# Graph-attention layer in float32: maxima's transfers on another queue, first and last attention batch with written-out orders

## The chip, the cores and the metric

One core of a Trainium2 chip. The metric is the time of one execution on the device in microseconds (us). Before the change it is 2007.66 us, the median of three runs (2001.81 to 2012.01). The engines are TensorE (PE in the rows: matrix products), VectorE (DVE), ScalarE (ACT), GpSimd (POOL) and SyncE (SP, which only issues DMA transfers here). DMA transfers are issued by an engine into its queue and land later.

## The reference

The layer takes x (16 batches of 512 tokens by 384) and adj (16 by 512 by 512, added to the scores). 8 heads of 48 columns:

```
q = split_heads(x @ wq + bq); k = split_heads(x @ wk + bk); v = split_heads(x @ wv + bv)
scores = einsum('bhqd,bhkd->bhqk', q, k) * 48**-0.5 + adj[:, None]
attn = softmax(scores, axis=-1)
ctx = einsum('bhij,bhjd->bhid', attn, v).transpose(0, 2, 1, 3).reshape(b, n, d)
h = rmsnorm(x + ctx @ wo + bo, alpha1, gamma1)
y = rmsnorm(h + silu(h @ w1 + b1) @ w2 + b2, alpha2, gamma2)      # w1: 384 x 1536
out = layernorm(x + y)
```

with rmsnorm(x, alpha, gamma) = alpha * x * rsqrt(mean(x*x) + 1e-6) + gamma. All of it is float32.

## The kernel before

To keep float32's accuracy each operand of a matrix product is split in two parts, high and low, which TensorE reads in a format of fewer bits. A projection is three passes (high by high, low by high, high by low). So each split operand costs an instruction for its high part (mostly ScalarE) and one for its low part (VectorE or GpSimd).

The kernel has two phases. The attention phase (lines 310 to 1366) goes through the 16 batches, the feed-forward phase (from 1368) again through all of them. Between them the context of each batch lies in DRAM (ctx_dram).

**One attention batch.** For each of 8 heads and each of 4 tiles of 128 tokens:

- row_scores (L1176): one matmul, queries in rows, into one of two PSUM banks ps_r. VectorE adds adj and takes the row's maximum (row_maximum, L966), giving neg_max. A row score waits until the maximum two earlier is done.
- After the fourth tile the 512 maxima of the head are sent by a DMA of 2 KB into row 96 of q_rows (relay_maximum, L485 to L489, the DMA on L488, in SP's queue). This is the relay. Row 96 of the keys holds ones, so that the next product subtracts the maximum by itself.
- column_scores (L1186 with 97 rows, L1188): keys in rows, two matmuls into one of four banks ps_c. The first tile of a head waits for the relay. VectorE adds adj transposed (add_adj, L978), ScalarE takes the exponent (L801) and its high part (L808), GpSimd the low part p_lo (L663).
- attend (L1203): two matmuls for each tile, p_hi and p_lo, into a bank ps_g. ScalarE copies the result (stage_context, L190), SP stores it (L195).

Beside these stand the projections q and k in three parts each (nine matmuls a part, L1150) and v in four (nine each). The rows of q and k go out to DRAM (qk_dram, L470) and come back in another arrangement (load_rows, L482), in three groups of heads (0 and 1; 2 to 4; 5 to 7). Batch 0 takes its first group's rows from on-chip memory by ten short transfers (stack_first, L463), all counted in one semaphore per kind.

**The order** is written out by hand for each engine: a function batch(b) on each lists what it does for batch b, including the start of batch b + 1 (its heads 0 and 1 get row scores at the end of batch b). TensorE and ScalarE loop over batches 1 to 14, SP, VectorE and GpSimd peel off one or two more. first and last switch parts off in batch 0 and batch 15. The two ps_g banks are shared by a fixed sequence of uses, SHARED_USES. Every engine works strictly in its order, and a wait on one instruction holds up all behind it. That holds for SP too: when a relay waits for its maximum, the loads and stores behind it wait as well.

**The last batch** (15) has no next batch to prepare. In its place stand the first batch's output projection (wo, L285), its first norm (first_power and add_gamma on GpSimd, L262 to L276), the transposes of the result (L296), and the split of W1 into high and low parts in six pieces (split_w1, L235 to L239), all on GpSimd: three of them inside the attention, three at the start of the feed-forward phase (L237 with adj_s as the raw buffer). GpSimd also adds and scales the context of batch 0 (divide_context, L214 and L219) and adds bo (L244), in batch 14.

## Time and profile before

| what | value |
|---|---|
| time, median of three runs | 2007.66 us |
| the profiled execution's own time | 2008.74 us |
| its span (first to last instruction) | 2007.0 us |
| mean granted TensorE clock | 0.967 of full speed |
| busy: TensorE / VectorE / ScalarE / GpSimd | 1892.8 / 1356.4 / 1123.1 / 1334.9 us |
| prologue and batch 0 | 0 to 108.66 us |
| batches 1 to 13 | 108.66 to 925.58 us |
| batch 14, batch 15 | to 994.30, to 1081.11 us |
| first feed-forward batch, to its down projection | to 1122.04 us |

A batch is counted from its first column score to the next batch's. In the rows, a tile's name before the arrow is what is written, those behind it are what is read; "97*128 97x512" are the shapes, x2 two instructions run together. A bracket says how long the engine stood idle before the instruction and what ended it. SPq and POOLq are those engines' sequencers. The granted clock has two levels, 1.2 and 2.4 GHz; 1.00 is the upper one, and a mean between shows for what share each held.

### The profile page before, as it was taken

Reading aid. Unit: us, or ns where it says so; the run is one execution under the profiler, and the core shown is the slowest. Engines: PE = TensorE matmul, PEld = TensorE weight load, DVE = VectorE, ACT = ScalarE, POOL = GpSimd, SP = SyncE. Lnnn points to the kernel's source line nnn. Section 1 sums busy time; section 2 is a strip of 40 time slices with the busy share of each in tenths; the row PEclk is TensorE's granted clock in tenths of the full one; section 3 lists DMA queues with packets and bytes.
Section 4 is the critical chain, followed back from the end, with each engine's and each line's share of the span. In section 5 each row is a group of like instructions: output and inputs, shape, how many; then the busy total and the mean of one; then the engine's idle time right before and its main releaser. Section 6 shows DMA issues by size and latency. Waiting matters only on the chain. (4 is left out here: it accounts for less than half of the span.)

```text
span 2007.0 us, 35573 instructions
## 1 busy us (share of the span) xinstructions
PE 1892.8 (94%) x8800; PEld 1639.8 (82%) x8800; DVE 1356.4 (68%) x2584; ACT 1123.1 (56%) x2101; POOL 1334.9 (67%) x1310
## 2 busy tenths in 40 slices
PE   5899999999999999999887899999999999999998
PEld 4677778777787777877665899999999999999997
DVE  4777768777787777877666665656665656566645
ACT  1777777776777767777556344344433443444433
POOL 1876677776777657767768776666676766666743
PEclk8999999999999999999888999999999999999999
DMA  6667865678655776577724222222211222222011
GB/s 206 176 171 199 230 179 163 177 193 231 191 158 163 199 218 184 169 197 211 205 64 142 75 79 83 84 84 84 83 53 42 77 80 84 84 84 84 16 40 40
DMA packets 167511, 264.89 MB, mean 132 GB/s; under 512 B 31024, under 2 KB 60208, under 8 KB 167472
## 3 DMA queue, kind: packets, MB, share of 16 engines
q1 hardware_dynamic: 167472, 264.44, 45.0%
q8 instruction: 16, 0.26, 0.0%
q14 instruction: 23, 0.19, 0.0%
HBM read 170.86 MB, written 92.27 MB: 131 GB/s over the span
## 5 line engine op out<-in xcount | busy, mean ns | idle before, releaser
L663 POOL TENSOR_TENSOR p_lo<-probs,p_hi 128x512 fp32r<-128x512 f32 x512 | 649.7, 1297 | 307.4 <-ACT p_hi L808 265.9
L966 DVE CUSTOM_DVE_ANT_0 row_logits<-ps_r,adj_s 128x512 f32<-128x512 f32 x512 | 352.5, 688 | 202.1 <-PE ps_r L1176 156.3
L801 ACT ACTIVATE probs<-probs 128x512 f32<-128x512 f32 x512 | 306.3, 623 | 138.2 <-DVE probs L978 138.0
L978 DVE TENSOR_TENSOR probs<-ps_c,adjT_s 128x512 f32<-128x512 f32 x512 | 340.5, 684 | 36.7 <-issue 17.8
L808 ACT ACTIVATE p_hi<-probs 128x512 fp32r<-128x512 f32 x512 | 307.3, 622 | 2.1
L1709 DVE TENSOR_TENSOR h_lo<-hidden,h_hi 128x512 fp32r<-128x512 f32 x192 | 174.3, 910 | 169.2 <-ACT h_hi L1613 169.1
L1186 PE MATMUL ps_c<-q_rows,k_rows 97*128 97x512 f32 x512 | 217.0, 424 | 55.0 <-DMA q_rows<-neg_max 54.7
L1820 PE MATMUL ps_y<-w_hi,h_hi 128*128 128x384 f32 x768 | 257.9, 336 | 0.0
L1820 PE MATMUL ps_y<-w_hi,h_lo 128*128 128x384 f32 x768 | 256.8, 334 | 0.0
L1820 PE MATMUL ps_y<-w_lo,h_hi 128*128 128x384 f32 x768 | 256.8, 334 | 0.0
L1203 PE MATMUL ps_g<-p_hi,v_s 128*112 128x512 f32 x512 | 210.2, 410 | 19.9 <-POOL p_lo L663 18.8
L1774 PE MATMUL ps_h<-in_hi,weights_hi 128*128 128x512 f32 x576 | 225.8, 392 | 0.5 <-PEq L313 0.5
L1774 PE MATMUL ps_h<-in_hi,weights_lo 128*128 128x512 f32 x576 | 225.2, 391 | 0.0
L1774 PE MATMUL ps_h<-in_lo,weights_hi 128*128 128x512 f32 x576 | 224.3, 389 | 0.0
L1188 PE MATMUL ps_c<-q_rows,k_rows 96*128 96x512 f32 x512 | 214.7, 419 | 0.0
L1176 PE MATMUL ps_r<-k_rows,q_rows 96*128 96x512 f32 x512 | 203.8, 429 | 10.6 <-DMA q_rows<-weights_lo 6.7
L1605 ACT ACTIVATE hidden<-ps_h,b_c 128x512 f32<-128x512 f32 x192 | 131.9, 687 | 145.7 <-PE ps_h L1774 145.5
L1203 PE MATMUL ps_g<-p_lo,v_s 128*112 128x512 f32 x512 | 208.1, 406 | 0.0
L1591 ACT ACTIVATE squares<-y 128x384 bf16<-128x384 f32 x64 | 33.5, 524 | 290.9 <-DVE y L1656 290.9
L1176 PEld LDWEIGHTS ps_r<-k_rows,q_rows 96*128 96x128 f32 x512 | 154.2, 311 | 41.6 <-DVE neg_max L966 13.9
L1186 PEld LDWEIGHTS ps_c<-q_rows,k_rows 97*128 97x128 f32 x512 | 102.4, 200 | 87.6 <-issue 36.1
L1820 PEld LDWEIGHTS ps_y<-w_lo,h_hi 128*128 128x128 f32 x768 | 144.2, 188 | 0.0
(118 smaller groups left out, 3825.5 us busy)
## 6 DMA issues: line engine op xcount, KB each, us to landing
ctx_dram<-ctx_stage SPq DMA_DIRECT2D x128, 224.0 KB, 3.0
k_rows<-qk_dram SPq DMA_DIRECT2D x96, 288.0 KB, 6.0
ctx_raw<-ctx_dram SPq DMA_DIRECT2D x15, 1792.0 KB, 7.8
qk_dram<-weights_hi SPq DMA_DIRECT2D x47, 512.0 KB, 2.8
qk_dram<-weights_lo SPq DMA_DIRECT2D x47, 512.0 KB, 3.8
q_rows<-qk_dram SPq DMA_DIRECT2D x64, 288.0 KB, 4.4
adj_s<-in_adj SPq DMA_DIRECT2D x64, 256.0 KB, 5.6
adjT_s<-in_adjT SPq DMA_DIRECT2D x64, 256.0 KB, 4.7
```

The source lines that it names most:

```text
L663: pool.tensor_tensor(p_lo[:, h % 2, kt, :], probs[:, h % 2, kt, :], p_hi[:, h % 2, kt, :].bitcast(FP32), ALU.subtract).then_inc(p_lo_done, 1)
L801: nc.scalar.activation(probs[:, h % 2, kt, :], probs[:, h % 2, kt, :], ACT.Exp).then_inc(exp_done, 1)
L808: nc.scalar.activation(p_hi[:, h % 2, kt, :], probs[:, h % 2, kt, :], ACT.Copy).then_inc(p_hi_done, 1)
L966: nc.vector.tensor_tensor_reduce(out=row_logits[:, :], in0=ps_r[qt % 2][:, :], in1=adj_s[:, qt, :], scale=-1.0, scalar=BIG, op0=ALU.add, o ...
L978: nc.vector.tensor_tensor(probs[:, h % 2, kt, :], ps_c[kt][:, :], adjT_s[:, kt, :], ALU.add).then_inc(logits_ready, 1)
L1176: nc.tensor.matmul(ps_r[qt % 2][:, :], lhsT=q_rows[0:PAIR, h, qt:N:TT], rhs=k1_rows[0:PAIR, h, :], start=True, stop=True).then_inc(rows_re ...
L1186: nc.tensor.matmul(ps_c[kt][:, :], lhsT=k1_rows[0:MAX_ROW + 1, h, toks], rhs=q_rows[0:MAX_ROW + 1, h, :], start=True, stop=False)
L1188: nc.tensor.matmul(ps_c[kt][:, :], lhsT=k2_rows[0:PAIR, h, toks], rhs=q_rows[0:PAIR, h, :], start=False, stop=True).then_inc(columns_ready, 1)
L1203: last = nc.tensor.matmul(out, lhsT=v_s[:, kt, h, :], rhs=p[:, h % 2, kt, :], start=(kt == 0 and part == 0), stop=(kt == TT - 1 and part = ...
L1709: nc.vector.tensor_tensor(h_lo[:, j, :], hidden[:, j % BUFS, :], h_hi[:, j, :].bitcast(FP32), ALU.subtract).then_inc(h_lo_done, 1)
L1774: last = nc.tensor.matmul(out_ps, lhsT=lhsT, rhs=rhs, start=(n == 0), stop=(n == 3 * len(pairs) - 1))
L1820: end = nc.tensor.matmul(ps_y[t % 2][:, 0:D], lhsT=lhsT, rhs=rhs, start=(n == 0), stop=(n == 3 * JT - 1))
```

## The change

1. **The relays** leave SP's queue. ScalarE waits for the maxima and issues them into its own DMA queue, eight in a batch, each at a written place among its exponents and high parts.
2. **The steady batch** has a new order on TensorE, VectorE, ScalarE, GpSimd and SP. In SHARED_USES k1 stands ahead of pv4.
3. **Batch 0 and the prologue** have an order of their own on every engine. Projection k1 comes before the first row score. Each head of the first group has its own semaphore (first_stacked), so head 0 waits for five transfers, not ten. Loads are re-ordered; only adjT's first tile is loaded ahead of the stacking. The row of ones is set by GpSimd, after its split of wk.
4. **Batch 15** has an order of its own. Eight of the 32 p_lo go to VectorE (VECTOR_LOWS). Of W1's six pieces ScalarE makes the high part and GpSimd the low part, all inside the attention; their raw data go to w1_raw, to the free context pieces of ctx_raw and to adj_s. Of the first norm VectorE takes the mean square and gamma, GpSimd keeps the power. The transposes come after the first tile of the last head's attend. The second context is loaded after the last W1 piece.
5. **Context of batch 0**: GpSimd adds it in batch 13, scales it in batch 14 and adds bo in batch 15.

SP's queue in the loop, at the loads of the next batch's second group of heads (q_rows and k_rows from qk_dram), before:

```order
L482 ISA
L482 DMA k_rows<-qk_dram 48x3x512 x2
L482 ISA
L482 DMA k_rows<-qk_dram 48x3x512
L118 ISA
L488 DMA q_rows<-neg_max 1x128x4
L194 REGISTER_ALU
L195 ISA
L195 DMA ctx_dram<-ctx_stage 112x512
```

and after:

```order
L490 ISA
L490 DMA k_rows<-qk_dram 48x3x512 x2
L490 ISA
L490 DMA k_rows<-qk_dram 48x3x512
L461 DMA adjT_s<-in_adjT 128x512
L461 ISA
```

The relay of the next batch's head 0 (L488) with its wait (L118) stood between the loads of k_rows and those of adjT; now nothing stands between them.

ScalarE's queue at the end of the loop, after (L843 the exponents, L850 the high parts), with the two relays of the next batch's heads 0 and 1:

```order
L118 ISA
L861 DMA q_rows<-neg_max 1x128x4
L118 REGISTER_ALU
L843 ACTIVATE probs<-probs 128x512
L850 ACTIVATE p_hi<-probs 128x512 x2
L118 REGISTER_ALU
L843 ACTIVATE probs<-probs 128x512 x2
L850 ACTIVATE p_hi<-probs 128x512 x2
L806 REGISTER_ALU
L818 ACTIVATE weights_lo<-ps_g,bq_c 128x512
L118 REGISTER_ALU
L861 DMA q_rows<-neg_max 1x128x4
```

and the same place before:

```order
L801 ACTIVATE probs<-probs 128x512
L808 ACTIVATE p_hi<-probs 128x512
L765 REGISTER_ALU
L776 ACTIVATE weights_lo<-ps_g,bq_c 128x512
L118 REGISTER_ALU
L801 ACTIVATE probs<-probs 128x512
L808 ACTIVATE p_hi<-probs 128x512 x2
L933 REGISTER_ALU
L933 COMPARE_AND_BRANCH
```

The two transfers (L861) are new there: the first with its wait ahead of the last head's second exponent, the second as the loop's last instruction.

TensorE at the loop's end, from the third part of q's projection to the first column score of the next round (L1186 before, L1539 after), before:

```order
L1176 MATMUL ps_r<-k_rows,q_rows 128x512
L1203 MATMUL ps_g<-p_hi,v_s 112x512
L1203 MATMUL ps_g<-p_lo,v_s 112x512
L109 REGISTER_ALU
L1176 MATMUL ps_r<-k_rows,q_rows 128x512
L1203 MATMUL ps_g<-p_hi,v_s 112x512
L1203 MATMUL ps_g<-p_lo,v_s 112x512
L109 REGISTER_ALU
L1176 MATMUL ps_r<-k_rows,q_rows 128x512
L1354 REGISTER_ALU
L1354 COMPARE_AND_BRANCH
L1186 MATMUL ps_c<-q_rows,k_rows 128x512
```

and after:

```order
L1527 MATMUL ps_r<-k_rows,q_rows 128x512
L109 REGISTER_ALU
L1527 MATMUL ps_r<-k_rows,q_rows 128x512
L1561 MATMUL ps_g<-p_hi,v_s 112x512
L1561 MATMUL ps_g<-p_lo,v_s 112x512
L1561 MATMUL ps_g<-p_hi,v_s 112x512
L1561 MATMUL ps_g<-p_lo,v_s 112x512
L1862 REGISTER_ALU
L1862 COMPARE_AND_BRANCH
L1527 MATMUL ps_r<-k_rows,q_rows 128x512
L1539 MATMUL ps_c<-q_rows,k_rows 128x512
```

Before, the last row scores of head 1 alternate with attend, and the column score is the first of the round. Now the row scores come first, attend's four matmuls close the round, and a row score of head 2 opens the next one ahead of the column score.

GpSimd in batch 15, with the first pieces of W1 (weights_hi, weights_lo) and of the norm (rms), before:

```order
L663 TENSOR_TENSOR p_lo<-probs,p_hi 128x512 x12
L237 CAST weights_hi<-w_raw 128x768
L239 TENSOR_TENSOR weights_lo<-w_raw,weights_hi 128x768
L663 TENSOR_TENSOR p_lo<-probs,p_hi 128x512 x8
L237 CAST weights_hi<-w_raw 128x768
L239 TENSOR_TENSOR weights_lo<-w_raw,weights_hi 128x768
L663 TENSOR_TENSOR p_lo<-probs,p_hi 128x512 x4
L237 CAST weights_hi<-w_raw 128x768
L239 TENSOR_TENSOR weights_lo<-w_raw,weights_hi 128x768
```

and after:

```order
L686 TENSOR_TENSOR p_lo<-probs,p_hi 128x512 x12
L692 TENSOR_TENSOR weights_lo<-w_raw,weights_hi 128x768
L686 TENSOR_TENSOR p_lo<-probs,p_hi 128x512
L692 TENSOR_TENSOR weights_lo<-ctx_raw,weights_hi 128x768
L686 TENSOR_TENSOR p_lo<-probs,p_hi 128x512 x2
L715 TENSOR_TENSOR rms<-mean_sq,minus_half 128x1
L686 TENSOR_TENSOR p_lo<-probs,p_hi 128x512
L715 TENSOR_TENSOR rms<-mean_sq,minus_half 128x1
L686 TENSOR_TENSOR p_lo<-probs,p_hi 128x512
L715 TENSOR_TENSOR rms<-mean_sq,minus_half 128x1
```

The casts to the high part are gone from this queue, the low parts stand later, and the first norm keeps one instruction for each tile.

The diff, cut:

```diff
-FIRST_STACKS = {kind: len(GROUPS[0]) * len(parts) for kind, parts in STACKS.items()}
+VECTOR_LOWS = [(3, 3), (4, 3), (5, 2), (6, 2), (6, 3), (7, 1), (7, 2), (7, 3)]
...
-               "q0", "pv2", "k0", "pv3", "q1", "pv4", "k1", "pv5", "pv6", "q2"]
+               "q0", "pv2", "k0", "pv3", "q1", "k1", "pv4", "pv5", "pv6", "q2"]
...
-    def split_w1(self, pool, raw, hi, lo, loaded, no):
-        pool.wait_ge(loaded, DMA)
-        pool.tensor_copy(hi, raw).then_inc(self.w1_hi_done, 1)
-        pool.wait_ge(self.w1_hi_done, no + 1)
-        pool.tensor_tensor(lo, raw, hi.bitcast(FP32), ALU.subtract).then_inc(self.w1_lo_done, 1)
...
             at = W1_ORDER.index(i)
-            if at < W1_EARLY or at == KT * W1_PARTS - 1:
+            if at in (0, KT * W1_PARTS - 1):
                 raw = w1_raw[:, :]
+            elif at < W1_EARLY:
+                raw = shared.ctx_raw[:, :, :].rearrange("p k n -> p (k n)")[:, (at - 1) * W1_COLS:at * W1_COLS]
             else:
                 half = 2 * (at - W1_EARLY)
                 raw = adj_s[:, half:half + 2, :].rearrange("p t n -> p (t n)")[:, 0:W1_COLS]
...
-                        .then_inc(rows_loaded[kind][0], DMA)
+                        .then_inc(first_stacked[h], DMA)
...
-            def relay_maximum(b, h):
-
-                wait_apart(sp, max_done, score_no(b, h, TT - 1), consts_loaded)
-                sp.dma_start(q_rows[MAX_ROW:MAX_ROW + 1, h, :].bitcast(FP32), neg_max[:, h % 4, :])\
-                    .then_inc(max_relayed[h % 2], DMA)
-
             def load_w1(i):
                 raw, src, _, _ = w1_part(i)
+                at = W1_ORDER.index(i)
+                if 0 < at < W1_EARLY:
+                    sp.wait_ge(shared.ctx_split, KT)
+                elif at == KT * W1_PARTS - 1:
+                    sp.wait_ge(w1_lo_done, 1)
+                elif at > 0:
+                    sp.wait_ge(max_done, score_no(LAST, H - 1, TT - 1))
...
+            def load_wo():
+                for kind in "qk":
+                    wait_stored(sp, kind, 1, 0)
+                sp.dma_start(wo_raw, wo.rearrange("(k p) d -> p k d", p=P)).then_inc(wo_loaded, DMA)
+
+            def load_second_context():
+
+                for par in range(2):
+                    sp.wait_ge(ctx_stored[par], DMA * H)
+                sp.wait_ge(w1_lo_done, W1_EARLY)
+                shared.load_context(sp, ctx_dram, 1)
...
+            def w1_low(i):
                 raw, _, hi, lo = w1_part(i)
-                shared.split_w1(pool, raw, hi, lo, w1_loaded[i], W1_ORDER.index(i))
+                pool.wait_ge(shared.w1_hi_done, W1_ORDER.index(i) + 1)
+                pool.tensor_tensor(lo, raw, hi.bitcast(FP32), ALU.subtract).then_inc(w1_lo_done, 1)
...
+            def last_power(t):
+                pool.wait_ge(shared.mean1_ready, t + 1)
+                pool.tensor_tensor(shared.rms[:, t:t + 1], shared.mean_sq[:, t:t + 1], shared.minus_half[:, t:t + 1],
+                                   ALU.pow).then_inc(shared.rms1_ready, 1)
...
+            def relay_maximum(b, h):
+
+                wait_apart(act, max_done, score_no(b, h, TT - 1), consts_ready)
+                act.dma_start(q_rows[MAX_ROW:MAX_ROW + 1, h, :].bitcast(FP32), neg_max[:, h % 4, :])\
+                    .then_inc(max_relayed[h % 2], DMA)
...
+            def first_context_high(k):
+                if k == 0:
+
+                    act.wait_ge(shared.consts_loaded, 5 * DMA)
+                    act.wait_ge(proj_ready, 2 * KT * B)
+                    act.wait_ge(v_ready, TT * B)
+                shared.context_high(act, xT_hi, 0, k)
+
+            def w1_high(i):
+                raw, _, hi, _ = w1_part(i)
+                act.wait_ge(w1_loaded[i], DMA)
+                if i in W1_ORDER[0:2]:
+                    act.wait_ge(proj_ready, proj_no(LAST, "qk"[W1_ORDER.index(i)], 2))
+                if i == W1_ORDER[2]:
+                    act.wait_ge(v_ready, TT * B)
+                    for kind in "qk":
+                        wait_stored(act, kind, 2, LAST)
+                nc.scalar.activation(hi, raw, ACT.Copy).then_inc(shared.w1_hi_done, 1)
+
...
+                relay_maximum(b, 7)
+                probs_high(b, 5, 3)
                 exponent(b, 6, 0)
                 stage_context(b, 4)
-                probs_high(b, 5, 3)
-                probs_high(b, 6, 0)
                 exponent(b, 6, 1, 2)
-                probs_high(b, 6, 1)
-                stage_context(b, 5)
+                probs_high(b, 6, 0, 1)
+                exponent(b, 6, 3)
                 probs_high(b, 6, 2)
-                exponent(b, 6, 3)
                 exponent(b, 7, 0)
                 probs_high(b, 6, 3)
+                stage_context(b, 5)
+                relay_maximum(b + 1, 0)
                 exponent(b, 7, 1)
-                probs_high(b, 7, 0)
-                exponent(b, 7, 2)
...
+            def probs_low(h, kt):
+                dve.wait_ge(p_hi_done, score_no(LAST, h, kt))
+                dve.wait_ge(pv_ready, H * LAST + h - 1)
+                nc.vector.tensor_tensor(p_lo[:, h % 2, kt, :], probs[:, h % 2, kt, :], p_hi[:, h % 2, kt, :].bitcast(FP32),
+                                        ALU.subtract).then_inc(p_lo_by_vector, 1)
...
+            def mean_square(t):
+                dve.wait_ge(shared.squared1, t + 1)
+                nc.vector.tensor_scalar(shared.mean_sq[:, t:t + 1], shared.sum_sq[:, t:t + 1], 1.0 / D, EPS_RMS,
+                                        ALU.mult, ALU.add).then_inc(shared.mean1_ready, 1)
+
+            def last_gamma(t):
+                dve.wait_ge(shared.scaled1, t + 1)
+                nc.vector.tensor_tensor(shared.x1[:, t, :], shared.x1[:, t, :], shared.gamma1_b[:, :], ALU.add)\
+                    .then_inc(shared.x1_ready, 1)
...
+                    elif (h, kt) in VECTOR_LOWS:
+                        pe.wait_ge(p_lo_by_vector, VECTOR_LOWS.index((h, kt)) + 1)
...
+                column_scores(LAST, 7, 0, 1, 2)
+                attend(LAST, 5, 0, 1, 2, 3)
+                column_scores(LAST, 7, 3)
+                attend(LAST, 6, 0, 1, 2, 3)
+                attend(LAST, 7, 0)
+                pe.wait_ge(logits_ready, score_no(LAST, H - 1, TT - 1))
+                shared.transpose_x1(pe, x1T_banks, 0)
+                attend(LAST, 7, 1, 2, 3)
 
...
```

## Rows read from the trace of the kernel before

**Rows 1.** Stretches: busy us (instructions) per engine; PE clock; DMA share; GB/s

```profile
0.00:108.66 108.66, 78.71 (x295) 61.06 (x296) 67.81 (x140) 51.60 (x92) 55.96 (x48) 0.92 0.68 195
108.66:925.58 816.92, 773.44 (x3250) 636.26 (x3251) 614.04 (x1374) 592.97 (x1104) 571.97 (x453) 0.96 0.68 190
420.91:481.88 60.97, 57.74 (x252) 47.48 (x251) 48.81 (x111) 46.37 (x87) 47.05 (x38) 1.00 0.70 198
925.58:994.30 68.72, 61.52 (x252) 49.92 (x251) 50.49 (x111) 45.87 (x86) 55.91 (x46) 0.93 0.69 192
994.30:1081.11 86.81, 67.80 (x254) 52.17 (x254) 53.24 (x105) 48.52 (x95) 59.73 (x53) 0.82 0.34 102
1081.11:1122.04 40.93, 33.64 (x145) 28.75 (x146) 31.97 (x26) 24.28 (x36) 32.20 (x22) 0.92 0.53 168
```

**Rows 2.** Waits of TensorE in the loop: us in total, times, longest

```profile
PE ps_c L1186 <- DMA q_rows<-neg_max: 46.1, 26, 3.6
PE ps_r L1176 <- DVE neg_max L966: 0.3, 1, 0.3
```

**Rows 3.** Waits of TensorE in batch 6

```profile
PE ps_c L1186 <- DMA q_rows<-neg_max: 3.0, 2, 2.4
```

**Rows 4.** Timeline of TensorE, 159 to 172 (start, us, engine, line, operation)

```profile
163.17 0.40 PE L1176 MATMUL ps_r<-k_rows,q_rows 96*128 96x512 f32 x1
...
168.04 0.50 PE L1176 MATMUL ps_r<-k_rows,q_rows 96*128 96x512 f32 x1
170.86 0.49 PE L1186 MATMUL ps_c<-q_rows,k_rows 97*128 97x512 f32 x1 [2.31 <-DMA q_rows<-neg_max]
```

**Rows 5.** Timeline of VectorE there

```profile
164.35 0.69 DVE L966 CUSTOM_DVE_ANT_0 row_logits<-ps_r,adj_s 128x512 f32<-128x512 f32 x1 [0.35 <-DMA adj_s<-in_adj]
```

**Rows 6.** Timeline of SP's queue there

```profile
161.76 1.30 SPq L482 DMA_DIRECT2D k_rows<-qk_dram  x3
165.13 0.49 SPq L488 DMA_DIRECT2D q_rows<-neg_max  x1
```

**Rows 7.** The tile neg_max in the loop (min/median/max)

```profile
L488 SPq DMA_DIRECT2D q_rows<-neg_max x103: 468/475/503, 118.3 to 921.5; - x103
...
DMA to landing us min/median/max: 1.9/3.0/6.8
```

**Rows 8.** Waits of TensorE in batch 14

```profile
PE ps_g L1203 <- POOL p_lo L663: 6.1, 2, 3.7
```

**Rows 9.** Timeline of TensorE in the prologue

```profile
23.70 1.24 PE L1176 MATMUL ps_r<-k_rows,q_rows 96*128 96x512 f32 x2 [6.66 <-DMA q_rows<-weights_lo]
...
45.57 0.79 PE L1186 MATMUL ps_c<-q_rows,k_rows 97*128 97x512 f32 x1 [7.00 <-DMA q_rows<-neg_max]
```

**Rows 10.** Timeline of VectorE in the prologue

```profile
31.61 0.08 DVE L966 DVE_READ_ACCUMULATOR2_ANT neg_max<- 128x1 f32 x1
```

**Rows 11.** Timeline of SP's queue in the prologue

```profile
41.56 1.19 SPq L488 DMA_DIRECT2D q_rows<-neg_max  x2
```

**Rows 12.** Groups of GpSimd's instructions in batch 15 (busy, mean ns, idle before)

```profile
L663 POOL TENSOR_TENSOR p_lo<-probs,p_hi 128x512 fp32r<-128x512 f32 x34 | 45.0, 1344 | 8.8 <-ACT p_hi L808 8.8
L239 POOL TENSOR_TENSOR weights_lo<-w_raw,weights_hi 128x768 fp32r<-128x768 f32 x3 | 5.5, 1821 | 0.2
...
L237 POOL CAST weights_hi<-w_raw 128x768 fp32r<-128x768 f32 x3 | 2.5, 824 | 13.2 <-DMA w_raw<-in_w 13.2
```

**Rows 13.** Waits of TensorE in most of batch 15

```profile
PE ps_g L1203 <- POOL p_lo L663: 8.2, 2, 4.7
```

**Rows 14.** Waits of TensorE at batch 15's end

```profile
PE ps_c L296 <- issue: 5.7, 1, 5.7
```

**Rows 15.** Waits of SP's queue in batch 6

```profile
SPq L120 <- DVE neg_max L966: 21.3, 9, 7.2
```

**Rows 16.** Waits of TensorE in prologue and batch 0

```profile
PE ps_r L1176 <- DVE neg_max L966: 2.9, 4, 1.2
```

## What the change is predicted to do

> **What bounds the kernel now.** I read first the busy time and clock by stretches [rows 1], cut where a batch's first column score starts. The first stretch holds the prologue and batch 0 (108.66 us), the second the 13 batches of the loop, 1 to 13: 816.92/13 = 62.84 us each. Batch 14 takes 68.72, batch 15 (to the first feed-forward matmul) 86.81, the feed-forward's first batch 40.93 to its down projection. In all of them TensorE is the fullest engine: 773.44 of 816.92 in the loop, where VectorE has 614, ScalarE 593, GpSimd 572. So a microsecond is to be had only where TensorE waits, or where its clock is at half: the loop's mean granted clock is 0.96 of 2.4 GHz.
>
> Then I asked what TensorE waits for in the loop. One group stands there: the column scores wait 46.1 us for the maxima's transfer, in 26 waits, two a batch, while the row scores wait 0.3 us for VectorE [rows 2]. Batch 6, which ran at a granted clock of 1.00, is the yardstick: 60.97 us with 3.0 us of these waits [rows 1, 3], so 57.97 without. The mean batch of 62.84 has 46.1/13 = 3.55 of waits; the other 62.84 − 57.97 − 3.55 = 1.3 I put down to the clock, which falls after a wait: at a mean of 0.96, half speed holds 8% of the stretch and costs half of that, 2.5 us a batch as an upper end.
>
> One such wait, step by step. Head 0's last row score starts at 163.17, VectorE's maximum of it at 164.35 for 0.69 (it had waited 0.35 for adj), the relay is issued at 165.13, TensorE runs dry with the matmul of 168.04 and goes on at 170.86 [rows 4 to 6]. Issue to use is 5.73 us; landing takes 1.9 to 6.8 us in the loop, median 3.0 [rows 7]. SP issued three loads of 288 KB of k rows from 161.76 on, just ahead of this relay [rows 6]. The late ones are those that stand behind such loads.
>
> **The change part by part.**
>
> *Relays on ScalarE's queue.* Removed from SP: 8 issues a batch; added to ScalarE: 8 × 0.475 = 3.8 us, as one took on SP [rows 7]. ScalarE then has 46.37 + 3.8 = 50.2 us of work in a batch of 58 [rows 1], so the issues cost nothing by themselves. No trace row shows a 2 KB transfer issued beside another engine's loads. Bounds: it lands as now behind loads (5.73 from issue to use), or as the fastest in the loop (1.9). I take 2.5, nearer the fast end and the median of 3.0, since the slow cases stand behind loads of their own queue. The relay waits for max_done on ScalarE, where exponents and p_hi are queued behind it, and behind those p_lo on GpSimd and the attention matmuls.
>
> The Trainium skill speaks to both ends. DMA: Bandwidth & Descriptors, section "Issuing engines are not separate DMA queues", says that transfers started by any engine run on the same 16 DMA engines and interleave, so that a second issuer saves only sequencer time: by that the landing stays and the first rival below holds. The Trainium skill, DMA: Bandwidth & Descriptors, section "Queues, rings and completion order", says that each DMA engine goes round between the queues packet by packet: by that a short transfer on a queue of its own passes the loads, and the sum below holds. The trace of before, with one queue in use, cannot tell them apart.
>
> *The loop's new order.* Between head 0's last row score and its first column score TensorE has 21 matmuls before and 24 after; at (168.04 − 163.17)/21 = 0.232 us each [rows 4] that is 4.87 and 5.57 us. For head 7 it is 17 and 20, so 3.94 and 4.64. What must fit in: 165.04 − 163.17 = 1.9 for the maximum, 0.1 to the issue, 2.5 for landing, 4.5 in all. Both fit, head 7 by 0.14 only; I leave 0.3 us a batch for it. Forecast for a batch: 57.97 + 0.3 = 58.3 us. Thirteen batches: 13 × (62.84 − 58.3) = 59 us. Upper end: TensorE's busy time of batch 6 alone, 57.74, gives 66; lower end from the first rival, 29.
>
> *Batch 14.* Its 68.72 us hold 6.1 us of waits for GpSimd's p_lo [rows 8], at clock 0.93 [rows 1]. GpSimd's two context passes and add_bo all stood in this batch; now the sum stands in batch 13, the scaling in 14, add_bo in 15. GpSimd had 55.91 us in batch 14 and 47.05 in batch 6 [rows 1], so 8.9 us of extra work, of which now about a third falls on each of three batches: 50 of 58. I take a steady batch plus 0.7, 59.0: gain 9.7 (6 for the waits alone, 11 to 57.97).
>
> *Prologue and batch 0.* TensorE waits 6.66 us for the first q rows (to 23.70) and 7.00 for the first maxima (to 45.57) [rows 9]. The first wait covers ten stacking transfers, where head 0 needs five; with its own semaphore I put the first row score at 19.3, 4.4 earlier. The second is the queue's order: the maximum read at 31.61 was issued by SP only at 41.56, 9.9 us later [rows 10, 11], behind stores that wait for projections. On ScalarE that wait is gone. From 19.3 the four row scores and maxima take about 4.5 us (1.9, and three more at 0.69 [rows 5] and a pause each), issue and landing 2.6, and 2 more stand for the q2 projection ahead of it: the first column score at about 28.5, 17 us earlier. Next late are the rows of the second group of heads, which go through DRAM and hold head 2's scores; that takes back some 3. The stretch has a clock of 0.92, so up to 8.7 us lost at half speed; with half of that regained, the sum is 17 − 3 + 4 = 18 us (10 to 25: the 9.9 alone, or all of the waits and of the clock).
>
> *Batch 15.* GpSimd had 45.0 us of p_lo in 34 instructions, 13.2 us of waiting for W1 pieces inside its queue, and 8.0 of splitting them [rows 12]. Behind it TensorE waited 8.2 us for p_lo [rows 13], and near the end 5.7 in issue at the transposes [rows 14]; the clock is 0.82 [rows 1], so half speed in 36% of 86.81 us, a loss of 15.6. Now 8 p_lo go to VectorE, each about 0.69 like its instruction of this size in [rows 5], with 8 small ones of the norm about 7.5 us in all: 53.24 + 7.5 = 60.7. W1's high halves go to ScalarE, 6 × 0.82 by the nearest row, GpSimd's cast [rows 12], and with the relays it has 48.52 + 4.9 + 3.8 = 57.2. GpSimd keeps 24 p_lo, six low halves of 1.82 and little else, 47 us. The p_lo wait goes and half the clock's loss: 8.2 + 7.8 = 16; the transposes now stand where the norm is ready, which returns 3 of the 5.7. Gain 19, to about 68 us (8 for the p_lo waits alone, 26 if VectorE's 60.7 were the end).
>
> *Feed-forward, first batch.* GpSimd no longer splits three W1 parts at its start, 3 × (0.82 + 1.82) = 7.9 us [rows 12] ahead of the next context. Since TensorE is busy 33.64 of 40.93 [rows 1], at most 7.3 can come back; the second context is loaded later, which can eat it. I take 4 (0 to 8).
>
> **Sum.** 59 + 9.7 + 18 + 19 + 4 = 109.7 off the profiled span of 2007.0: 1897.3, and 1.7 us lie outside the span (2008.74 in all): 1899.0. The profiled run was 1.1 above the median of 2007.66, so 1898.
>
> **The rivals.**
>
> *The landing stays.* The relay lands as late as now wherever loads are in flight. For: the DMA share is 0.68 in the loop [rows 1], so packets meet everywhere. Against: the issue that meets no load of its own queue lands in 1.9. Need is 1.9 + 0.1 + 5.73 = 7.7 against 5.57, so 2.1 us of wait where there were 2.8; with the 0.7 us of added distance in each of two waits, and part of the clock's loss, 2.2 a batch: 29 + 9 + 17 + 16 + 4 = 75, so 1933. Chance 0.17.
>
> *Slower: ScalarE held by the relays.* SP waited 21.3 us a batch for maxima [rows 15]. If ScalarE reaches its relays as early as SP did, these waits stand in front of exponents: 46.37 + 3.8 + 21.3 = 71.5 us, and ScalarE is the bound. It decides once such waits exceed 58.3 − 50.2 = 8 us a batch. Price from there: 14 × (71.5 − 62.84) = 121 more, with 50 us of gains at both ends still there: 2079; at half the waits, 60.8, the loop still gains 2 a batch, and the time is 1930. Against: each relay stands among exponents of work that is later than its maximum. Chance 0.05 for a time above before.
>
> *Row maxima hold the row scores.* Two banks take the row scores, so the one after next waits for VectorE. In the after kernel ten places have at most 1.63 us between a row score and the next but one, four before; the prologue's such waits took up to 1.2 us each (2.9 in four) [rows 16]. Ten by 0.5 a batch gives back 5 × 14 = 70 at most, three fifths as a middle: 42, so 1940. Against: 0.3 us in the whole loop now [rows 2]. Chance 0.08.
>
> *Only the ends gain.* The loop is as long as before, the relay's delay being made by another late step (adj's loads, as the 0.35 in [rows 5]): 1898 + 59 = 1957. Chance 0.06.
>
> **How the numbers follow.** Forecast 0.62, the landing stays 0.17, row maxima 0.08, only the ends 0.06, ScalarE held 0.05, anything else 0.02. All upper ends of the gains (66 + 11 + 25 + 26 + 8 = 136) give 1871, all lower ones (29 + 6 + 10 + 8 + 0 = 53) 1954. The range runs from 1868 to 1950, and holds the landing's and the row maxima's rivals; the likeliest case alone has 1875 to 1925. 0.5% is 10 us, about what a measurement of this kernel can tell from no change: faster 0.93, within 0.02, slower 0.05.
>
> **What would show it.** In the changed kernel's loop the waits of column scores for maxima fall from 46.1 to under 5 us, the median landing from 3.0 to about 2.2, batches take 58 to 59 us at clock 0.99 or 1.00. ScalarE's waits for VectorE stay under 8 a batch. In batch 0 the first column score starts before 32. In batch 15 no wait for p_lo above 2 us. Wrong it is if landing stays at 3 us or above, if row scores wait for VectorE over 1 us a batch, or if ScalarE is the last to be waited for.

## The result and the profile after

The changed kernel takes 1960.12 us, the median of four runs (1956.29 to 1961.59), against 2006.56 before (four runs; three of them gave the 2007.66 above): a ratio of 0.9765, 95% interval 0.9735 to 0.9794. That is faster, by 46 us; forecast were 110, and the time lies outside the range of 1868 to 1950.

The stretches of the changed kernel, cut as in [rows 1] (prologue and batch 0, batches 1 to 13, batch 5 alone, batch 14, batch 15, the feed-forward's first batch to its down projection); columns as there:

```profile
0.00:98.08 98.08, 78.86 (x297) 60.78 (x297) 64.64 (x137) 51.68 (x91) 56.33 (x47) 0.93 0.77 218
98.08:896.53 798.45, 765.25 (x3250) 628.85 (x3251) 610.49 (x1379) 602.97 (x1107) 579.89 (x460) 0.97 0.69 195
341.92:402.26 60.34, 57.67 (x251) 47.46 (x251) 46.56 (x105) 46.33 (x85) 43.74 (x36) 1.00 0.70 198
896.53:960.13 63.60, 60.95 (x251) 49.47 (x251) 50.16 (x111) 46.36 (x86) 49.02 (x40) 0.95 0.71 205
960.13:1031.93 71.80, 60.96 (x253) 49.38 (x252) 65.34 (x118) 51.95 (x99) 51.74 (x39) 0.90 0.43 120
1031.93:1069.40 37.47, 33.47 (x144) 28.63 (x145) 24.63 (x25) 24.14 (x35) 21.49 (x16) 0.91 0.55 183
```

Set against the terms of the sum:

| stretch | gain forecast | gain measured |
|---|---|---|
| batches 1 to 13 | 59 | 816.92 − 798.45 = 18.5 |
| batch 14 | 9.7 | 68.72 − 63.60 = 5.1 |
| prologue and batch 0 | 18 | 108.66 − 98.08 = 10.6 |
| batch 15 | 19 | 86.81 − 71.80 = 15.0 |
| feed-forward, first batch | 4 | 40.93 − 37.47 = 3.5 |
| sum | 109.7 | 52.7 (the spans: 2007.0 − 1954.5 = 52.5) |

The traces gain 52.5 us and the medians 46, since the profiled execution of the changed kernel was the fastest of its four. Single stretches vary more: nine other traces below have the same first stretch, at 99.6 to 103.0 us, and nine have the same batch 15, at 71.0 to 77.5. So the 10.6 is the upper end of what this first stretch gains, and the 15.0 lies inside a range of 9.3 to 15.8.

Forty of the missing 57 us belong to the loop. A batch there takes 61.4 us, not 58.3 (60.7 and 61.1 in the traces of runs 11 and 12 below, whose loop is the same). TensorE's waits in the loop (us in total, times, longest), which answer to [rows 2], and the relay's landing, which answers to [rows 7]:

```profile
PE ps_c L1539 <- DMA q_rows<-neg_max: 28.6, 23, 2.4
PE ps_r L1527 <- DMA k_rows<-qk_dram: 4.2, 3, 2.2
...
L861 ACTq DMA_DIRECT2D q_rows<-neg_max x104: 476/477/503, 98.2 to 891.9; - x104
...
DMA to landing us min/median/max: 1.9/4.1/7.8
```

The wait for maxima was to fall from 46.1 to under 5 and fell to 28.6. The landing was to fall from a median of 3.0 to about 2.2 and rose to 4.1. Batch 5 is the full-clock yardstick here: 60.34 us, of which 1.85 and 0.72 are waits for maxima, so about 57.8 of work, where batch 6 of before had 57.97. The work is as forecast; the waits stayed.

One of them, in batch 4: TensorE, ScalarE's queue and SP's queue (start, us, engine, line, operation):

```profile
329.87 0.39 PE L1527 MATMUL ps_r<-k_rows,q_rows 96*128 96x512 f32 x1
331.95 0.50 PE L1539 MATMUL ps_c<-q_rows,k_rows 97*128 97x512 f32 x1 [1.69 <-DMA q_rows<-neg_max]
```

```profile
326.62 0.48 ACTq L861 DMA_DIRECT2D q_rows<-neg_max  x1
```

```profile
321.70 1.30 SPq L490 DMA_DIRECT2D k_rows<-qk_dram  x3
323.77 0.42 SPq L478 DMA_DIRECT2D qk_dram<-weights_lo  x1
325.60 0.35 SPq L455 DMA_DIRECT2D adj_s<-in_adj  x1
326.29 0.40 SPq L478 DMA_DIRECT2D qk_dram<-weights_hi  x1
327.00 0.34 SPq L455 DMA_DIRECT2D adj_s<-in_adj  x1
327.59 0.61 SPq L195 DMA_DIRECT2D ctx_dram<-ctx_stage  x1
329.85 0.83 SPq L490 DMA_DIRECT2D q_rows<-qk_dram  x2
331.78 1.30 SPq L490 DMA_DIRECT2D k_rows<-qk_dram  x3
333.62 2.96 SPq L461 DMA_DIRECT2D adjT_s<-in_adjT  x3
```

Head 7's relay is issued at 326.62, 0.09 after its maximum, and TensorE goes on 5.33 us later. Around it SP issues three loads of k rows, two stores of 512 KB and two loads of adj. Before, SP waited for this same maximum and issued the relay first; the stores and loads behind it came later. Now SP waits for maxima only where a load of adj needs its place, 34.9 + 4.1 us in the loop, where it was 251.9 + 23.3 before (the first of each is shown):

```profile
SPq L120 <- DVE neg_max L966: 251.9, 96, 7.2
SPq L120 <- DVE neg_max L1184: 34.9, 36, 1.4
```

The loads of the next batch go out between 317 and 338, in a third of the batch, where the relays of heads 7, 0 and 1 go out as well. They are only a little closer than before (18.2 us from the first load of adj to the last of adjT, 20.3 before); what changed more is how much stands ahead of a relay. When head 7's relay is issued, 1664 KB of other transfers have been issued and have not landed (1088 before); for head 0 it is 1376 (1152). These are medians over batches 1 to 13, worked out from the issue, size and landing of every transfer in the traces.

The legs of the two relays that bound TensorE, medians over batches 1 to 13, worked out from the trace's records (the last but one is to the last of the relay's 128 packets of 16 bytes; idle is the time since the start of the matmul before, less 0.232 us for that matmul, so the sums stand a little above the profile's waits):

| head, kernel | last row score to maximum | to issue | issue to last packet | TensorE idle before the column score, sum |
|---|---|---|---|---|
| 0, before | 2.34 | 0.08 | 4.66 | 35.8 |
| 0, after | 1.26 | 0.09 | 5.15 | 10.5 |
| 7, before | 1.39 | 0.08 | 3.27 | 16.0 |
| 7, after | 1.34 | 0.09 | 4.73 | 23.8 |

Head 0 gained a microsecond where VectorE no longer waits for adj (8.9 us in the loop before, none after), and by the longer distance. Both lost on the transfer itself, head 7 by 1.5 us, twice the 0.7 that its longer distance was to give.

### The profile page after: what moved, and what is told of

Same layout as the page of the kernel before. It is cut to its first block and busy times, and to the rows that moved or that the text cites. A ratio compares the mean times of both kernels' runs of the same rounds, so it can differ in the third digit from the quotient of the medians.

```text
span 1954.5 us, 35472 instructions
## 1 busy us (share of the span) xinstructions
PE 1877.4 (96%) x8800; PEld 1629.0 (83%) x8800; DVE 1356.4 (69%) x2599; ACT 1136.7 (58%) x2107; POOL 1319.0 (67%) x1289
## 5 line engine op out<-in xcount | busy, mean ns | idle before, releaser
L686 POOL TENSOR_TENSOR p_lo<-probs,p_hi 128x512 fp32r<-128x512 f32 x504 | 641.3, 1299 | 275.8 <-ACT p_hi L850 231.5
L843 ACT ACTIVATE probs<-probs 128x512 f32<-128x512 f32 x512 | 312.2, 624 | 103.8 <-DVE probs L1201 99.8
L850 ACT ACTIVATE p_hi<-probs 128x512 fp32r<-128x512 f32 x512 | 307.5, 622 | 61.7 <-DVE neg_max L1184 47.6
L1539 PE MATMUL ps_c<-q_rows,k_rows 97*128 97x512 f32 x512 | 215.5, 421 | 38.6 <-DMA q_rows<-neg_max 37.7
L1527 PE MATMUL ps_r<-k_rows,q_rows 96*128 96x512 f32 x512 | 213.8, 431 | 13.8 <-DMA q_rows<-qk_dram 4.2
L1539 PEld LDWEIGHTS ps_c<-q_rows,k_rows 97*128 97x128 f32 x512 | 102.2, 200 | 64.0 <-DMA q_rows<-neg_max 38.4
L2320 PEld LDWEIGHTS ps_y<-w_hi,h_hi 128*128 128x128 f32 x768 | 144.2, 188 | 0.0
```

The lines of the kernel that those rows point to most:

```text
L686: pool.tensor_tensor(p_lo[:, h % 2, kt, :], probs[:, h % 2, kt, :], p_hi[:, h % 2, kt, :].bitcast(FP32), ALU.subtract).then_inc(p_lo_done, 1)
L843: nc.scalar.activation(probs[:, h % 2, kt, :], probs[:, h % 2, kt, :], ACT.Exp).then_inc(exp_done, 1)
L850: nc.scalar.activation(p_hi[:, h % 2, kt, :], probs[:, h % 2, kt, :], ACT.Copy).then_inc(p_hi_done, 1)
L1527: nc.tensor.matmul(ps_r[qt % 2][:, :], lhsT=q_rows[0:PAIR, h, qt:N:TT], rhs=k1_rows[0:PAIR, h, :], start=True, stop=True).then_inc(rows_re ...
L1539: nc.tensor.matmul(ps_c[kt][:, :], lhsT=k1_rows[0:MAX_ROW + 1, h, toks], rhs=q_rows[0:MAX_ROW + 1, h, :], start=True, stop=False)
L2320: end = nc.tensor.matmul(ps_y[t % 2][:, 0:D], lhsT=lhsT, rhs=rhs, start=(n == 0), stop=(n == 3 * JT - 1))
```

## The experiments

Two theories stood after this. **L**: a relay's landing is set by the transfers that are in flight beside it, whatever queue it is in; the change also lets SP issue more of them ahead of a relay. **Q**: a queue of its own passes the loads, and something in the new order spoilt it. Rivals of single runs are named with them. Each run has its own runs of the kernel before on the same chip; ratios are to these.

**1. The queue alone, SP's pace kept.** The kernel before; relay_maximum stands in ScalarE's order where the maxima were done in the trace, and SP only waits where its relays stood (eight places a batch, the ends too; two are shown):

```diff
-                wait_apart(sp, max_done, score_no(b, h, TT - 1), consts_loaded)
-                sp.dma_start(q_rows[MAX_ROW:MAX_ROW + 1, h, :].bitcast(FP32), neg_max[:, h % 4, :])\
+                wait_apart(act, max_done, score_no(b, h, TT - 1), consts_ready)
+                act.dma_start(q_rows[MAX_ROW:MAX_ROW + 1, h, :].bitcast(FP32), neg_max[:, h % 4, :])\
                     .then_inc(max_relayed[h % 2], DMA)
...
+            def await_maximum(b, h):
+
+                wait_apart(sp, max_done, score_no(b, h, TT - 1), consts_loaded)
...
-                relay_maximum(b, 2)
+                await_maximum(b, 2)
...
                 probs_high(b, 0, 0)
+                relay_maximum(b, 2)
```

> The kernel before, with the relays alone moved: ScalarE waits for the maxima and issues them on its own queue, at the places where they were done in the trace; SP keeps its waits for the same maxima, so that its loads go out no earlier. Theory L (the landing is set by the loads in flight, whatever the queue): median landing in the loop stays at 2.7 to 3.5 us, a batch takes 62 to 63 us, the prologue gains at most 3, time 1995 to 2010 us. Rival Q (a queue of its own passes the loads, and what the changed kernel lost came from its new order): landing 2.0 to 2.4, a batch 59 to 60, time about 1955 to 1970.

Measured: 2014.35 us against 2007.96, ratio 1.0031 (1.0009 to 1.0053). Loop stretch, TensorE's wait and landing:

```profile
106.55:934.86 828.31, 778.14 (x3251) 638.59 (x3251) 615.15 (x1378) 598.37 (x1106) 576.94 (x455) 0.96 0.67 188
```

```profile
PE ps_c L1202 <- DMA q_rows<-neg_max: 51.0, 24, 4.1
```

```profile
DMA to landing us min/median/max: 1.9/2.6/6.8
```

63.7 us a batch, where L had 62 to 63 and Q 59 to 60. The median landing, 2.6, is a little under L's 2.7 to 3.5. The two relays that bind went apart. Head 7's last packet came 2.68 us after issue (3.27 before), and the idle time for it fell from 16.0 to 8.0 us; 896 KB were in flight where it was 1088. Head 0's came at 4.93 (4.66), and its idle time rose from 35.8 to 46.4, mostly because its maximum came 0.75 us later: VectorE waited 17.4 us for adj in the loop (8.9 before). Why adj came later the run doesn't show. The time stands 4 us above what L expected. Q falls: it had 2.0 to 2.4 for the landing and 1955 to 1970 for the time, and the queue by itself gains no time here.

**2. The queue alone, SP not held.** The same without `await_maximum`; only the W1 loads that write adj's place keep their wait for the last maximum.

```diff
-                await_maximum(b, 2)
...
-                await_maximum(b, 7)
...
-                await_maximum(b + 1, 0)
...
-                await_maximum(LAST, 7)
+                sp.wait_ge(max_done, score_no(LAST, H - 1, TT - 1))
```

> The kernel before with the relays on ScalarE's queue as in the run beside it, and without SP's waits for the maxima. Theory L: SP now issues its loads earlier and closer together, landing rises to 3.5 to 4.5 us, a batch takes 61.5 to 64, the first column score comes earlier by 5 to 9, time 1985 to 2010 us. Rival Q: landing 2.0 to 2.4, time 1940 to 1960.

Measured: 2040.09 us, ratio 1.0154 (1.0135 to 1.0172). In the loop:

```profile
106.52:961.77 855.25, 787.46 (x3251) 647.00 (x3251) 616.44 (x1378) 597.00 (x1105) 576.00 (x455) 0.94 0.68 182
```

```profile
PE ps_c L1183 <- DMA q_rows<-neg_max: 72.1, 27, 4.7
```

```profile
DMA to landing us min/median/max: 1.9/3.4/7.6
```

65.8 us a batch, and waits of 72.1. Slower than L expected by 30 us, so L's size was too small, its direction right: against run 1 the last packet of head 0's relay came at 5.91 us (4.93) and that of head 7's at 4.53 (2.68), and the batch grew with them. ScalarE issued head 0's relay 0.34 us after its maximum (0.09 in run 1), which is the smaller part. Here stands what the first part of the change does by itself. SP's waits for the maxima, 21.3 us a batch in [rows 15], were a pace for the loads; taking them away cost 1.3% (2040.09 against 2014.35).

**3. The new order, the loop's relays back on SP.** The changed kernel, the relays of heads 2 to 7 and of the next batch's heads 0 and 1 in SP's order:

```diff
                 load_rows(b + 1, "q", 0)
+                relay_maximum(b, 6)
...
                 store_projection(b + 1, "k", 1)
+                relay_maximum(b, 7)
...
                 load_adjT(b + 1, 0)
+                relay_maximum(b + 1, 0)
```

> The changed kernel, with the relays of its loop (heads 2 to 7 of batches 1 to 14 and heads 0 and 1 of the batch behind) back in SP's queue, at the places where the maxima were done in its trace; all else, the ends too, as in the changed kernel. Theory L: the queue does not matter much, landing 2.5 to 4 us, a batch 60.5 to 63, time 1950 to 1980 us. Rival Q: the own queue is what gained in the loop, so a batch goes back to 62.8 or above and the time to 1980 to 2000.

Measured: 1956.32 us, ratio 0.9747 (0.9715 to 0.9779), the changed kernel's 0.9765 within it. A batch takes 61.6 us, the median landing is 4.2 (L had 2.5 to 4). TensorE's waits in the loop:

```profile
PE ps_r L1533 <- DMA k_rows<-qk_dram: 17.8, 13, 2.5
PE ps_c L1545 <- DMA q_rows<-neg_max: 14.4, 19, 1.1
```

In time it is as L expected: in the new order the queue makes no difference, and what the loop gained needs the order and not the queue. The waits did move. SP again waits for maxima, so those of column scores halved (14.4 us, 28.6 in the changed kernel), and the k rows behind came later (17.8 us, 4.2).

**4. Fewer loads in flight.** The changed kernel without the eight loads of adj and adjT in the loop; from batch 2 on those of batch 1 are used again.

```diff
-                load_adj(b + 1, 0)
-                load_adj(b + 1, 1)
...
-                load_adjT(b + 1, 3)
...
-                        wait_apart(dve, adj_loaded[qt], DMA * (b + 1), consts_loaded)
+                        dve.wait_ge(adj_loaded[qt], DMA if isinstance(b, int) and b == 0 else 2 * DMA)
```

> The changed kernel without the loads of adj and adjT for batches 2 to 15 (those of batch 1 are used again), so that 8 of the loads of a batch are not in flight when the relays of heads 7, 0 and 1 go out; nothing else is moved. Theory L: median landing falls from 4.1 to 2.0 to 2.8 us, TensorE's waits for maxima in the loop from 28.6 to under 8 us, a batch takes 58 to 59.3, time 1915 to 1935 us. Rival A (the wait is ScalarE's: relays issued late or held in its order): landing and waits as now, time 1950 to 1962.

Measured: 1909.69 us (two runs), ratio 0.9504 (0.9482 to 0.9527). In the loop:

```profile
101.33:855.15 753.82, 744.46 (x3250) 616.99 (x3251) 605.81 (x1375) 602.84 (x1106) 579.35 (x458) 1.00 0.61 170
```

```profile
PE ps_c L1531 <- DMA q_rows<-neg_max: 9.1, 15, 1.2
```

```profile
DMA to landing us min/median/max: 1.9/3.5/7.4
```

58.0 us a batch at a clock of 1.00: the forecast's 58.3, once those loads are gone. ScalarE's order, rival A, was not the limit. The time came out 5 us under L's range, the waits 1 us over. L's landing figure missed, though: the median over all heads is 3.5, since heads 0 and 2 still meet loads of rows (4.6 and 4.4 to the last packet). Head 7, where most of the wait stood, went from 4.73 to 2.43 and its idle time in the loop from 23.8 to 0.5 us. So it is the loads at the moment of one relay that count, not a mean.

**5. adjT's loads alone left out.** As run 4, but adj is loaded.

```diff
-                load_adjT(b + 1, 0)
-                load_adjT(b + 1, 1)
-                load_adjT(b + 1, 2)
...
-                load_adjT(b + 1, 3)
```

> The changed kernel without the loads of adjT alone for batches 2 to 15 (those of batch 1 are used again); the loads of adj stay. In the changed kernel adjT's loads are issued just before and while head 0's relay goes out, those of adj and of the second group's rows while head 7's does. Theory L (loads in flight at that moment): head 0's and head 1's relays land sooner (head 0: last packet 5.2 us after issue, now under 3.5), head 7's stays at 4.5 or so, TensorE's waits in the loop fall from 28.6 to 15 to 24 us, time 1935 to 1950 us. Rival V (the sheer volume of a batch's loads counts, not their moment): head 7's relay lands sooner as well, time 1915 to 1935.

Measured: 1941.66 us (two runs), ratio 0.9682 (0.9656 to 0.9708). Head 0's last packet came 4.00 us after issue (5.15 in the changed kernel), head 1's 1.33 (1.94); head 7's 4.97 (4.73). The waits of the loop:

```profile
PE ps_c L1535 <- DMA q_rows<-neg_max: 26.9, 19, 3.0
```

The time is as L had it, and so is the direction of the heads: those beside adjT's loads gained, though head 0 not to under 3.5, and head 7, which lies ahead of these loads, did not. Rival V, that the volume of a batch counts, falls. But the wait of TensorE fell by 1.7 us only, not to 15 to 24, and the loop is 14 us shorter than the changed kernel's. The waits for k rows are gone (4.2 us), and most of the rest goes with the clock (0.98 against 0.97); the same loop took 9 us less in run 11's trace than in the changed kernel's, so the 14 are not all adjT's.

**6. adjT's loads behind head 0's relay.** Nothing left out:

```diff
                 load_rows(b + 1, "k", 1)
-                load_adjT(b + 1, 0)
-                load_adjT(b + 1, 1)
-                load_adjT(b + 1, 2)
                 shared.store_context(sp, ctx_dram, b, 4)
+                wait_apart(sp, max_relayed[0], DMA * (H // 2 * (b + 1) + 1), consts_loaded)
+                load_adjT(b + 1, 0)
+                load_adjT(b + 1, 1)
+                load_adjT(b + 1, 2)
                 load_adjT(b + 1, 3)
```

> The changed kernel, with SP waiting for the landing of the next batch's head-0 relay before it issues adjT's four loads; the fourth head's context is stored ahead of that wait. Nothing is left out. Theory L: head 0's relay lands within 3.5 us of issue, its waits (some 0.5 us a batch) go; adjT comes 3 to 5 us later, which the four column banks may or may not hide: 1940 to 1962 us. Rival D (adjT is needed at once): the column scores of head 1 wait for VectorE, time above 1965.

Measured: 1942.28 us (1933.98 to 1949.03), ratio 0.9682 (0.9644 to 0.9720), faster than the changed kernel by about 0.8%. The loop's stretch and waits:

```profile
100.87:881.76 780.89, 757.03 (x3250) 622.98 (x3251) 610.18 (x1377) 603.10 (x1106) 579.75 (x458) 0.99 0.69 198
```

```profile
PE ps_c L1540 <- DMA q_rows<-neg_max: 23.9, 16, 2.0
```

60.1 us a batch (60.7 to 61.4 in the three traces of the changed loop). Head 0's last packet came 3.68 us after issue (L had under 3.5), and its idle time fell from 10.5 to 3.4 us; head 7 is as it was. It took one wait and a store ahead of it in SP's order, and all the bytes still moved, at 198 GB/s against 195. Rival D, that adjT comes too late, didn't show.

**7. Head 7's relay protected as well.** As run 6, and SP waits for head 7's maximum ahead of the store of the second q projection:

```diff
+                wait_apart(sp, max_done, score_no(b, H - 1, TT - 1), consts_loaded)
                 store_projection(b + 1, "q", 1)
```

> As the run beside it, and SP also waits for the maxima of head 7 before it stores the next batch's second q projection, so that this store, the one of k and two loads of adj behind it go out with or after head 7's relay. Theory L: head 7's relay lands within 3.5 us where it took 4.7, a batch takes 59 to 60.3, time 1925 to 1945 us. Rival D: the second group's rows come 3 us later and the row scores of head 2 wait for them, time 1955 to 1985.

Measured: 1984.46 us, ratio 0.9894 (0.9850 to 0.9938). In the loop TensorE waited for:

```profile
PE ps_r L1529 <- DMA k_rows<-qk_dram: 21.6, 12, 2.9
PE ps_r L1529 <- DVE neg_max L1186: 10.8, 22, 1.2
...
PE ps_c L1541 <- DMA q_rows<-neg_max: 1.3, 1, 1.3
```

Both mechanisms came true at once; the time is rival D's. With the stores held back, head 7's last packet came 1.33 us after issue, on the same queue and at the same place in ScalarE's order, and the waits for maxima are all but gone, 1.3 us. That is L for this relay. But the rows of the second group of heads, which go through these stores, came late (21.6 us). The two loads of adj behind them came late too, so VectorE waited 13.5 us for adj and TensorE 10.8 for VectorE. That cost more: 62.9 us a batch.

**8. Head 7's column score three matmuls later.** As run 6, and on TensorE:

```diff
                 row_scores(b + 1, 0, 1)
-                column_scores(b, 7, 0)
                 attend(b, 5, 3)
                 row_scores(b + 1, 0, 2)
-                column_scores(b, 7, 1, 2)
+                column_scores(b, 7, 0, 1, 2)
```

> The kernel with adjT's loads gated on head 0's relay, and on TensorE the first column score of head 7 three matmuls later (behind the last attend of head 5 and a row score of the next batch): the distance from head 7's last row score goes from 20 to 23 matmuls, 4.65 to 5.35 us. Theory L: the relay lands as before (last packet 4.9 us after issue), so the wait for it, some 1.6 us a batch, falls by 0.7 and with it some half clock: 1925 to 1937 us. Rival P (column scores or attend of head 6 come late in its place): 1938 to 1950.

Measured: 1933.38 us (1930.66 to 1935.43), ratio 0.9634 (0.9615 to 0.9652). Loop stretch and waits:

```profile
100.83:875.25 774.42, 761.50 (x3251) 620.59 (x3251) 608.75 (x1377) 603.13 (x1107) 580.81 (x459) 0.99 0.69 200
```

```profile
PE ps_c L1540 <- DMA q_rows<-neg_max: 10.2, 16, 1.2
PE ps_r L1528 <- DMA k_rows<-qk_dram: 2.1, 3, 1.3
```

As L had it: the relay lands as late as before (4.75), the work ahead of its use is longer, and its idle time fell from 23.8 to 13.2 us. This is the fastest of the complete kernels, 3.7% under the kernel before and 1.3% under the changed one (0.9634/0.9765 = 0.987).

**9. One load of adj moved behind a store.** As run 8, and in SP's order:

```diff
-                load_adj(b + 1, 2)
                 store_projection(b + 1, "k", 1)
+                load_adj(b + 1, 2)
```

> As the run beside it, with the third load of adj behind the store of the second k projection, so that less stands in flight ahead of head 7's relay. Theory L: its last packet comes 4.2 to 4.7 us after issue, 1920 to 1935 us. Rival R (adj comes late for the next batch's third row maximum, so head 0's relay is issued later): 2 to 10 us slower than the run beside it.

Measured: 1941.94 us (1938.63 to 1952.25), ratio 0.9688 (0.9654 to 0.9722), some 9 us slower than the run beside it, which is rival R's upper end, but not R's cause: VectorE waited 0.3 us for adj in the whole loop. Head 7's last packet came at 3.00, sooner than L's 4.2, and the idle time for it fell from 13.2 to 3.4 us. In its place the row scores waited 10.6 us for k rows (2.1 in run 8) and 2.9 for VectorE. That is the balance of run 7 in small. Only 5 of the 9 us stand in the loop (779.36 against 774.42); 4 stand in batch 15, whose order is the same.

**10. The pace without the new queue.** Run 3 with head 0's relay ahead of adjT's loads in SP's order.

```diff
+                shared.store_context(sp, ctx_dram, b, 4)
+                relay_maximum(b + 1, 0)
                 load_adjT(b + 1, 0)
-                relay_maximum(b + 1, 0)
                 load_adjT(b + 1, 1)
                 load_adjT(b + 1, 2)
-                shared.store_context(sp, ctx_dram, b, 4)
```

> The changed kernel with the loop's relays back in SP's queue, and head 0's relay ahead of adjT's loads there. Theory L: it is the pace of the loads that counts, not the queue, so this equals the kernel with the gate and ScalarE's queue (1942 us): 1934 to 1952. Rival Q (the own queue is worth something once the loads are paced): 1955 or above.

Measured: 1950.72 us, ratio 0.9720 (0.9703 to 0.9736). Within L's range, and faster than run 3 (0.9747) by little; run 6, the same pace with ScalarE's queue, has 0.9682 with an interval that overlaps. In the loop alone their traces stand at 60.2 and 60.1 us a batch; 3.4 us more lie in batch 15 (77.3 against 73.8), whose order is the same. A worth of the own queue, once the loads are paced, of some 0.4% by the medians is neither shown nor excluded.

**11. Both heads' stacking awaited again.** The changed kernel, where head 0 waits for all ten transfers:

```diff
-                        pe.wait_ge(first_stacked[h], DMA * (ROW_LOADS["q"] + ROW_LOADS["k"]))
+                        for stacked in first_stacked[h:]:
+                            pe.wait_ge(stacked, DMA * (ROW_LOADS["q"] + ROW_LOADS["k"]))
```

> The changed kernel, where the first row score of head 0 waits for the ten stacking transfers of both heads again, as before the change. By the prediction's account the first row score then comes 3 to 4.4 us later: 1962 to 1965 us. Rival H (the second group's rows set batch 0's pace, so that the first 4 us are covered): within 2 us of the changed kernel.

Measured: 1965.51 us, but from 1952.65 to 1971.94, so the time tells nothing. The trace does: the first row score starts at 22.68 with a wait of 4.73, where it starts at 18.05 in the changed kernel, the first column score at 33.98 against 29.47, and batch 0 then takes 69.8 us against 68.6. By these two traces the 4.5 us are not covered by what follows. But the loop starts at 103.74 here and at 98.1 to 103.0 in the ten traces with the changed kernel's first stretch, so one trace does not rule rival H out.

**12. Batch 15's p_lo all on GpSimd.** The changed kernel with the eight p_lo of VectorE back in GpSimd's order (two places shown):

```diff
-VECTOR_LOWS = [(3, 3), (4, 3), (5, 2), (6, 2), (6, 3), (7, 1), (7, 2), (7, 3)]
+VECTOR_LOWS = []
...
-                probs_low(LAST, 3, 2)
+                probs_low(LAST, 3, 2, 3)
...
-                probs_low(LAST, 7, 0)
+                probs_low(LAST, 7, 0, 1, 2, 3)
```

> The changed kernel with batch 15's eight p_lo of VectorE back on GpSimd, in the order of the tiles; W1's split and the norm stay shared out. By the prediction's account GpSimd then has 8 x 1.3 = 10.4 us more and TensorE waits for p_lo again, by 4 to 9 us: time 1964 to 1969 us. Rival N (the p_lo waits came from W1's loads inside GpSimd's queue, not from its load of work): within 2 us of the changed kernel.

Measured: 1958.87 us (1956.50 to 1960.56), the changed kernel's time. Batch 15 there took 73.4 us against 71.8 and TensorE waited for GpSimd's p_lo by 1.4 us in all. Rival N, so far as this run goes: VectorE's help is not what the batch gained by. That leaves, among others, the waits for W1's loads inside GpSimd's queue, 13.2 us in [rows 12], and the tail; these were not tried apart.

**Head 7's relay over all runs.** What had been issued and had not landed when the relay was issued, and the time to its last packet, medians over batches 1 to 13, worked out from the traces:

| run | KB of other transfers in flight | issue to last packet, us |
|---|---|---|
| 7 | 192 | 1.33 |
| 4 | 512 | 2.43 |
| 1 | 896 | 2.68 |
| before (SP's queue) | 1088 | 3.27 |
| 9 | 1216 | 3.00 |
| 3 and 10 (SP's queue) | 1472 | 3.87 and 3.99 |
| 5, 6 and 8 | 1472 | 4.97, 4.91 and 4.75 |
| 2 | 1600 | 4.53 |
| the changed kernel | 1664 | 4.73 |

The time grows with what is in flight, on both queues. At 1472 KB the relays on ScalarE's own queue took longer than those on SP's. Head 0's relay is less regular: at 1376 KB it took 3.68 to 5.15 us, so the sum of bytes is not all of it.

## Why the prediction was wrong, step by step

- **The relay's landing** is the step that failed: "I take 2.5, nearer the fast end and the median of 3.0, since the slow cases stand behind loads of their own queue". They stand behind what is in flight, in either of the two queues. Measured were 4.73 and 5.15 us to the last packet for the two relays that bind (5.34 and 5.94 from issue to use, where 2.5 stood in the sum) and a median landing of 4.1. Runs 1 and 3 show no gain of time from the queue, and runs 4 and 7 show the relay quick once the transfers beside it are gone. The price is 61.4 − 58.3 = 3.1 us a batch, 40 us in all (2.2 of the 3.1 are the waits for maxima, 0.3 those for k rows; the rest is put down to the clock and not shown apart), and 3.8 us more in batch 14 (63.6 against 59.8 in runs 6 and 8, whose loads are paced).
- **The rule against the change held.** By the Trainium skill, DMA: Bandwidth & Descriptors, section "Issuing engines are not separate DMA queues", transfers of all issuers share the same 16 DMA engines; the trace agrees, for head 0's relay took 4.93 us to its last packet on a queue of its own with SP's pace kept (run 1) and 4.66 before. The first rival built on it had a chance of 0.17 and a time of 1933. Its mechanism was the right one, its size was too good: it left the landing as it was (2.2 us a batch gained), while it rose (1.4 gained).
- **What had been overlooked** is in [rows 15] and was read for the wrong question. SP's 21.3 us of waiting for maxima were priced as a burden that might pass to ScalarE. Their other effect, that they held the stores and loads back until the relay was out, was left out. Run 2 against run 1 shows it: 1.3% slower.
- **The distances** on TensorE are longer as said, by three matmuls for each of the two heads, and more of the same works on: run 8 put three matmuls more ahead of head 7's column score and took 9 us off run 6, 6.5 of them in the loop. The maximum took 1.3 us of the 1.9 allowed.
- **ScalarE as the bound** and **row maxima at the row scores** did not come about: ScalarE is busy 602.97 of 798.45 us and waits 39.5 us for maxima in the loop, 3.0 a batch where the rival needed over 8. All its waits for VectorE are 8.8 a batch (7.2 before), a little over the 8 named as a sign, but TensorE doesn't wait for it. And no wait of row scores for VectorE stands among the loop's waits.
- **Prologue and batch 0.** The first row score came at 18.05 (19.3 forecast), the first column score at 29.47 (28.5 forecast). But batch 0 behind it took 68.6 us, where it took 63.1 before. "That takes back some 3" was too little: TensorE waited 4.2 us for the second group's q rows and 3.6 for a relay, as these rows of the stretch show, and of the clock's loss, half of which was to come back, little did (0.93 against 0.92).

```profile
PE ps_r L1527 <- DMA q_rows<-qk_dram: 4.2, 1, 4.2
PE ps_c L1539 <- DMA q_rows<-neg_max: 3.6, 1, 3.6
```

- **Batch 15** gained 15.0 of 19. About half of the gain is the clock's, as forecast: at 0.82 of 86.81 us it lost 15.6, at 0.90 of 71.80 some 7. GpSimd's p_lo are no longer waited for; in their place stand 2.2 us for VectorE's p_lo and two waits of 3 us, for a relay and for a row maximum:

```profile
PE ps_c L1539 <- DMA q_rows<-neg_max: 3.1, 1, 3.1
PE ps_r L1527 <- DVE neg_max L1184: 2.9, 1, 2.9
PE ps_g L1561 <- DVE p_lo L1210: 2.2, 2, 1.3
```

- **The feed-forward's first batch** gained 3.5 of 4; there the next context's low part is still waited for, 4.0 us where it was 7.3.
- **A rival's number by luck.** "Only the ends gain" gave 1957, close to the 1960.12. But it had the loop gain nothing and the rest all of its 50.7 us; the loop gained 18.5 and the rest 34.2.

What stays open: why a relay's first packet can come 2 to 3.5 us after issue in a queue that holds nothing else (1.1 when nothing is in flight). Nor do the runs say why 1376 KB in flight delay head 0's relay by so different times, or whether loads and stores count alike. In one late relay, head 7's in batch 4, most of the last eight packets come one every 0.086 us, about the length of one 2 KB packet of the loads (0.084); eight such turns are 0.7 us, a part of the lateness only, and most late relays have other gaps.

## What to carry to other kernels

Before a small transfer is moved to a queue of its own, look at which transfers are in flight when it is issued, and by what wait they were held back until now: here SP's order of relay first, loads behind was worth more than the queue. A late small transfer is helped by holding back what collides with it, if that has slack (run 6), or by more work between its issue and its use (run 8); where the colliding transfers are needed soon themselves, holding them only moves the wait (runs 3, 7 and 9). A wait that looks idle in a queue can be the pace of the transfers behind it.

## What was not expected of the hardware

The same 2 KB in 128 packets took 1.32 us from issue to last packet with nothing beside it on SP's queue (head 4 before), 1.33 with 192 KB in flight on ScalarE's (head 7 in run 7), and 4.73 and 5.15 with 1664 and 1376 KB (heads 7 and 0 in the changed kernel); on SP's queue it was up to 5.66 (head 0 in run 3). And TensorE's clock does not follow the sum of the waits: the loop of run 4 has 10.4 us of them at a granted clock of 1.00 over 754 us, but run 12 has 38.6 at 0.99 where the changed kernel, with the same loop, has 32.8 at 0.97.
